# Early-fusion transformer block on one core: image scores without zero products between, patches in two loads, softmax values ahead of linear scores

## The chip, the cores and the metric

The kernel runs on 1 core of one Trainium2 chip. The metric is device time in microseconds for one execution, lower is better. The engines are named as in the profile: PE is TensorE (PEld its weight loads), DVE VectorE, ACT ScalarE, POOL GpSimd, SP SyncE, which here only issues DMAs.

## The reference, cut to what matters

Eight sequences of 64 image tokens and 128 text tokens, width 192, all in float32. Four stages follow one another:

```python
# 1 image: patches (512 tokens x 768) -> 192, layernorm, + sinusoids
x = _layernorm(einsum(patches, patch_w) + patch_b) + pe
identity = x
x = ff(x)                       # 192 -> 768 -> 192, gelu
x = sparse_attn(x)              # windows of 64 tokens, 12 heads of 16
x = x + identity
x = ff(x) + x
# text: word_table[x_txt] + project(domain_table[itok]) + kind + place, layernorm
# 2 h = concat(image, text)     # 8 x 192 tokens x 192
# 3 one block: softmax attention (causal, window 64) and causal linear
#   attention side by side, merged, then an MLP 192 -> 768 -> 192
# 4 mixture of experts: 2 shared and 16 routed experts, top 2
```

In the image attention each of 8 windows has, for each of 12 heads, scores q k^T / 4 (64 x 64), a softmax over the keys, a product with v, and then one projection of all heads (`proj_w`).

## The kernel before, in words

The program is written engine by engine; each engine runs its own list of instructions in order and waits on semaphores that others increment. So the order in each list is written out by hand, and an instruction that waits holds everything behind it on its engine.

**Loads.** SP issues all weight and input loads in one row at the start (L405 to L430): `w_patch` and `patches` (1.5 MB) counted by `ld_patch`, then `ident`, `cols`, `rows` counted by `ld_const`, then those of the text (`ld_txt`), of the image layers (`ld_tok`) and of the attention block (`ld_attn`). POOL loads `ids`, the row numbers of the table gathers (L481), clears some tiles, gathers 8 x 128 rows of `domain_table` (L491), does powers for the layernorms of the patches (L499), and gathers from `word_table`.

**Zero products.** `spare(bank, n)` on PE (L1574) multiplies `zeros` by `ones_sq` n times into a bank that nobody reads: 128 x 192 products with no result, each recorded as two matmul instructions. `WARM` = 18 of them stand ahead of the patch products (L1580), then smaller groups between the steps of the image attention (L1720 to L1745) and in the block.

**Start on PE.** After `spare(7, WARM)` PE waits for `ld_patch` and `ld_const`, and does four tiles of 128 patches (L1565, six products and a bias row each). DVE takes the statistics of each tile, POOL the power, DVE then normalises (`zA`, L1020), adds constants to `pe_tab` after waiting for `ld_tok`, and prepares the one-hot text operands (`t_hot`, L1026 to L1029); PE goes on with the text products.

**Image attention.** The 512 image tokens are four tiles i of 128 (two windows). For each tile: PE `img_scores(i)` into four PSUM banks (banks 0 to 3 for tiles 0, 2, 3, banks 4 to 7 for tile 1; L1682); DVE `less_maximum(i)`: a maximum over keys (L1068) and its subtraction into `pA` (L1071, semaphore `a_sub`); ACT the exponent (L709); PE `img_turn_weights(i)`, six transposes (L1698); ACT copies them to `ptA` (L715, `a_ptc`); PE `img_outputs(i)`, the product with v (L1710); DVE `image_outputs(i)` divides by the sum into `oA` (L1117, L1118, `a_on`); PE `img_turn_outputs(i)`; ACT copies to `aTA` (L721, `a_at`). After the last tile, the projection of all 512 columns: two products of 128 rows (L1749) and two of 64 rows (L1751) into banks 2 and 3, then DVE adds bias and residual into `y1T` (L1152), which the next `tok_up` reads (L1613). Between its steps DVE also runs `norm_apply` (L1096) and `text_norms` (L1046) of the text tokens, and ahead of `y1T` two `norm_statistics` (L1085 to L1091).

**The block.** `step(q, j)` runs for four rounds q (two sequences each) and six units j. In one step PE does, in this order: `linear_values` of the unit before, `turn_weights(u - 1, 0)`, `scores`, `turn_weights(u - 1, 1)`, a first filler (other work of the round: at j = 2 the turn of `z`, at j = 4 a projection), then waits for DVE to have read the scores out of banks 0 and 1, does `linear_scores` (L1858, L1864) into the same banks, a second filler, `soft_values(u - 1)` (L1891, L1896: softmax weights `pts`, copied by ACT at L802, times values), and a third filler (at j = 2 `merge`, whose products are recorded at L1565; at j = 4 `narrow`).

## Time and profile before

| | |
|---|---|
| median of 3 runs | 777.05 us (776.98 to 777.45) |
| the profiled execution | 776.34 us |
| its span | 774.6 us |
| PE busy | 749.2 us (97%) |
| DVE, ACT, POOL busy | 300.1, 240.3, 211.5 us |
| granted TensorE clock | 0.998 of full |

Read it so: the span is nearly all PE, so time can only go where PE is idle, held back, or working on something that has no result. The page lists engines by busy time, the chain follows the work that ended last back to its releasers, the table by stage gives busy time of each engine in a stretch, and the timeline lists instructions in order with the idle time ahead of each in brackets. A row's second number is its duration, or for several merged instructions the time from the first's start to the last's end. `f32` matmuls are recorded as two instructions each.

### The profile page before, as it was taken

The numbers are of one execution on the slowest core, as the hardware profiler recorded it, in microseconds if no ns is written. First come the engines' busy times: TensorE is split into PE (matmuls) and PEld (weight loads), VectorE is DVE, ScalarE is ACT, GpSimd is POOL, SyncE is SP. The second block draws the span as 40 slices with busy tenths as digits, with TensorE's granted clock in tenths as the row PEclk, the third lists the DMA queues.
The fourth block names the chain that finished last, engine by engine and source line by source line (L and its number), as shares of the span: only waits on it lengthen the run. The fifth ranks groups of instructions, "written<-read, shape, count | busy, mean of one in ns | idle before, by whom it ended". The sixth has DMA issues, their size and how long they took to land.

```text
span 774.6 us, 16788 instructions
## 1 busy us (share of the span) xinstructions
PE 749.2 (97%) x6778; PEld 525.3 (68%) x6778; DVE 300.1 (39%) x788; ACT 240.3 (31%) x515; POOL 211.5 (27%) x285
## 2 busy tenths in 40 slices
PE   8999899999999999999999999999999999999996
PEld 7547664666666757566645565498888889888554
DVE  0435566455727645544341572212112112211233
ACT  0212343456455464554324301112222211222110
POOL 5526114562321313310010034311111111111263
PEclk9999999999999999999999999999999999999999
DMA  9600001800000000000000007179999999995132
GB/s 332 229 1 1 3 1 39 309 2 2 2 2 2 2 2 2 2 2 2 1 1 1 1 25 300 52 287 375 354 377 337 362 363 355 352 345 210 31 86 82
DMA packets 31948, 101.36 MB, mean 131 GB/s; under 512 B 4729, under 2 KB 18062, under 8 KB 26384
## 3 DMA queue, kind: packets, MB, share of 16 engines
q1 hardware_dynamic: 21904, 68.91, 24.6%
q0 software_dynamic: 9984, 31.61, 11.0%
q8 instruction: 44, 0.72, 0.4%
q14 instruction: 16, 0.13, 0.1%
HBM read 90.66 MB, written 9.83 MB: 130 GB/s over the span
## 4 chain that ended last, share of the span: by engine, by line
PE 85%; DVE 8%; ACT 2%; issue 2%; DMA 2%; POOL 1%; DVEq 0%; ACTq 0%; POOLq 0%
PE PS L1565 12%; PE PS L2335 9%; PE PS L2198 8%; PE PS L2212 6%; PE PS L2339 5%; PE PS L2200 4%; PE PS L2351 3%; PE PS L2303 2%; PE PS L1874 2%; PE PS L1571 2%; PE PS L2356 2%; PE PS L1858 1%; PE PS L1577 1%; PE PS L1645 1%; DVE sm L1309 1%
## 5 line engine op out<-in xcount | busy, mean ns | idle before, releaser
L1523 DVE TENSOR_TENSOR rh<-rsg,PS 128x768 f32<-128x768 f32 x32 | 30.5, 954 | 158.3 <-ACT rsg L979 158.3
L2335 PE MATMUL PS<-xt,w_rgu 128*128 128x128 f32 x576 | 70.1, 277 | 1.0 <-ACT rsg L979 1.0
L2335 PEld LDWEIGHTS PS<-xt,w_rgu 128*128 128x128 f32 x576 | 67.5, 192 | 3.1 <-issue 3.1
L979 ACT ACTIVATE rsg<-PS 128x768 f32<-128x768 f32 x32 | 25.9, 810 | 132.5 <-PE PS L2339 101.7
L2198 PE MATMUL PS<-X,w_sgu 128*128 128x512 f32 x132 | 64.3, 609 | 0.1
L659 POOL DMA_DIRECT2D y_slots<-ys x32 | 17.6, 549 | 156.8 <-ACT ys L971 156.8
L1565 PE MATMUL PS<-w_rdn,rh 128*128 128x192 f32 x288 | 50.9, 327 | 0.0
L809 ACT ACTIVATE pb<-sm,nm 128x128 f32<-128x128 f32 x144 | 42.2, 371 | 25.0 <-DVE nm L1313 24.9
L1565 PEld LDWEIGHTS PS<-w_rdn,rh 128*128 128x128 f32 x288 | 46.2, 191 | 0.4 <-issue 0.4
L802 ACT ACTIVATE pts<-PS 128x384 f32<-128x384 f32 x48 | 23.5, 489 | 68.8 <-PE PS L1874 68.3
L561 POOL TENSOR_TENSOR rs<-ve,minus_half 128x3 f32<-128x3 f32 x12 | 10.4, 870 | 125.5 <-DVE ve L1239 125.5
L2198 PEld LDWEIGHTS PS<-X,w_sgu 128*128 128x128 f32 x132 | 22.8, 190 | 30.9 <-issue 28.4
L2212 PE MATMUL PS<-w_sdn,gu 128*128 128x192 f32 x240 | 41.3, 328 | 0.0
L2212 PEld LDWEIGHTS PS<-w_sdn,gu 128*128 128x128 f32 x240 | 39.1, 190 | 2.3 <-issue 2.3
L2339 PE MATMUL PS<-xt,w_rgu 64*128 64x128 f32 x576 | 38.6, 281 | 0.0
L923 ACT ACTIVATE sg<-PS 128x512 f32<-128x512 f32 x20 | 11.9, 597 | 83.2 <-PE PS L2200 83.2
L1399 DVE TENSOR_TENSOR gu<-sg,PS 128x512 f32<-128x512 f32 x30 | 20.6, 686 | 43.9 <-ACT sg L923 29.3
L2200 PE MATMUL PS<-X,w_sgu 64*128 64x512 f32 x132 | 37.3, 641 | 0.0
L642 POOL DMA_INDIRECT x_slots<-h_sb,slot x24 | 24.1, 1004 | 45.4 <-DVE slot L1501 31.0
L1309 DVE COPY_PREDICATED sm<-keep,PS 128x640 f32<-128x640 int32 x24 | 21.0, 875 | 39.0 <-issue 38.8
L2339 PEld LDWEIGHTS PS<-xt,w_rgu 64*128 64x128 f32 x576 | 34.0, 188 | 2.9
L1577 PE MATMUL PS<-zeros,ones_sq 128*128 128x192 f32 x124 | 26.1, 354 | 3.4 <-POOL tv L487 3.4
(386 smaller groups left out, 1451.9 us busy)
## 6 DMA issues: line engine op xcount, KB each, us to landing
w_rgu<-in_wgu SPq DMA_DIRECT2D x24, 1152.0 KB, 8.0
w_pgu<-in_wgu SPq DMA_DIRECT2D x16, 1152.0 KB, 8.0
w_rdn<-in_wd POOLq DMA_DIRECT2D x22, 576.0 KB, 6.9
w_pdn<-in_wd POOLq DMA_DIRECT2D x16, 576.0 KB, 6.3
x_slots<-zeros SPq DMA_DIRECT2D x1, 3072.0 KB, 20.2
xs<-x_slots SPq DMA_DIRECT2D x32, 96.0 KB, 4.7
y_slots<-ys POOLq DMA_DIRECT2D x32, 96.0 KB, 6.0
w_sgu<-in_shared_gu SPq DMA_DIRECT2D x2, 1152.0 KB
```

The costliest lines, as they stand in the source:

```text
L642: pool.indirect_dma_start(x_slots, bass.IndirectOffsetOnAxis(ap=slot[:, k, t:t + 1].bitcast(U32), axis=0), h_sb[:, normal_at(t), :], None) ...
L809: e = act.activation(pb[:, u % 2, hh, at], sm[:, hh, at], ACT.Exp, bias=nm[:, hh, t:t + 1])
L979: act.activation(rsg[:, j, :], PS[:, 0:2, :].rearrange("p a b -> p (a b)")[:, 0:FF], ACT.Silu).then_inc(S["r_sg"], 1)
L1309: dve.copy_predicated(sm[:, :, 0:SQ], keep[:, :].rearrange("p (o k) -> p o k", o=1).broadcast_to([128, 2, SQ]), PS[:, 0:2, 0:SQ]).then_inc ...
L1523: dve.tensor_tensor(rh[:, j, :], rsg[:, j, :], PS[:, 2:4, :].rearrange("p a b -> p (a b)")[:, 0:FF], ALU.mult).then_inc(S["r_h"], 1)
L1565: mm = pe.matmul(dst, lhs, rhs, start=(k == 0), stop=(k == len(pairs) - 1))
L1577: pe.matmul(PS[:, bank, 0:D], ones_sq[:, :], zeros[:, :], start=True, stop=True)
L2198: pe.matmul(PS[:, 2 * c + n % 2, :], w_sgu[:, e, c, cols_m], x[:, c, :], start=True, stop=False)
L2200: mm = pe.matmul(PS[:, 2 * c + n % 2, :], w_sgu[REST[c], e, 2, cols_m], x[REST[c], 1 - c, :], start=False, stop=True)
L2212: mm = pe.matmul(PS[:, 5 - t // 2, D * (t % 2):D * (t % 2) + D], product(k, m)[:, 128 * t:128 * t + 128], w_sdn[:, e, m, :], start=(m == 0 ...
L2335: pe.matmul(dst(y, m), w[:, y, 128 * m:128 * m + 128], xt[:, j, y, :], start=(m % 4 == 0), stop=False, skip_group_check=True)
L2339: mm = pe.matmul(dst(y, m), w[REST[y], 2, 128 * m:128 * m + 128], xt[REST[y], j, 1 - y, :], start=False, stop=True, skip_group_check=True)
```

## The change

1. **Loads.** `ids` is issued by SP, first of all, instead of by POOL. `patches` is loaded in two halves: the first behind `w_patch`, the second behind the constants, after SP has waited for `ids` to land; both count on `ld_idx`. PE waits for the second half ahead of patch tile 2.
2. **`WARM`** is 9 instead of 18.
3. **Image attention on PE.** The groups of 5, 4, 1 and 2 zero products ahead of `img_scores(1)`, `img_scores(2)`, `img_outputs(3)` and the last turn are gone; the group of 3 is 2. Groups of 2, 2 and 1 remain.
4. **Image attention on DVE.** `norm_apply` of the first text half moves from between maxima 0 and 1 to behind `image_outputs(1)`; `text_norms(6, 7)` moves from ahead of maximum 1 to behind maximum 2.
5. **Projection in halves.** The 128-row products for the first 256 columns go ahead of `img_outputs(3)`, the 64-row products for them behind it, and the second half behind the last turn.
6. **Block.** At j = 2 and j = 4 of rounds 1 to 3, `soft_values(u - 1)` goes ahead of the wait for the scores' reading and of `linear_scores`.

```diff
-WARM = 18
+WARM = 9
...
         @block.sync
         def _(sp):
-            for dst, name in ((w_patch, "w_patch"), (patches, "patches")):
-                sp.dma_start(dst[:, :, :], a[name]).then_inc(ld_patch, 16)
+            sp.dma_start(ids[:, :, :], a["ids"]).then_inc(ld_idx, 16)
+            sp.dma_start(w_patch[:, :, :], a["w_patch"]).then_inc(ld_patch, 16)
+            sp.dma_start(patches[:, :, 0:NI // 2], a["patches"][:, :, 0:NI // 2]).then_inc(ld_patch, 16)
             for dst, name in ((ident, "ident"), (cols, "cols"), (rows, "rows")):
                 sp.dma_start(dst[:, :], a[name]).then_inc(ld_const, 16)
+            sp.wait_ge(ld_idx, 16)
+            sp.dma_start(patches[:, :, NI // 2:NI], a["patches"][:, :, NI // 2:NI]).then_inc(ld_idx, 16)
...
         @block.gpsimd
         def _(pool):
-            pool.dma_start(ids[:, :, :], a["ids"]).then_inc(ld_idx, 16)
...
             less_maximum(0)
-            norm_apply(in_h, in_acc, first_half, 0, "p_rs1", "p_x")
-            text_norms(6, 7)
             less_next_maximum(1)
             less_next_maximum(2)
+            text_norms(6, 7)
             image_outputs(0)
             less_next_maximum(3)
             image_outputs(1)
+            norm_apply(in_h, in_acc, first_half, 0, "p_rs1", "p_x")
...
             for i in range(IT):
+                if i == IT // 2:
+                    pe.wait_ge(ld_idx, 32)
...
             img_scores(0)
             pe.wait_ge(S["t_rd"], B)
-            spare(7, 5)
             img_scores(1)
-            pe.wait_ge(S["a_sub"], 1)
-            spare(0, 4)
             img_scores(2)
             pe.wait_ge(S["a_sub"], 2)
             img_turn_weights(0)
-            spare(7, 3)
+            spare(7, 2)
...
-            spare(7, 1)
+
+            def img_project(half):
+
+                at = slice(256 * half, 256 * half + 256)
+                for c in range(2):
+                    pe.matmul(PS[:, 2 + c, at], w_tproj[:, c, :], aTA[:, c, at], start=(half == 0), stop=False, skip_group_check=True)
+
+            def img_project_rest(half):
+
+                at = slice(256 * half, 256 * half + 256)
+                return [pe.matmul(PS[:, 2 + c, at], w_tproj[rows_c, 2, :], aTA[rows_c, 1 - c, at], start=False, stop=True,
+                                  skip_group_check=True) for c, rows_c in enumerate(REST)]
+
+            pe.wait_ge(S["a_ptc"], 3)
+            pe.wait_ge(S["a_at"], 2)
+            img_project(0)
             img_outputs(3)
-            pe.wait_ge(S["a_ptc"], IT)
-            spare(4, 2)
+            img_project_rest(0)
             img_turn_outputs(3)
             pe.wait_ge(S["a_at"], IT)
-            for c in range(2):
-                pe.matmul(PS[:, 2 + c, :], w_tproj[:, c, :], aTA[:, c, :], start=True, stop=False, skip_group_check=True)
-            for c, rows_c in enumerate(REST):
-                pe.matmul(PS[:, 2 + c, :], w_tproj[rows_c, 2, :], aTA[rows_c, 1 - c, :], start=False, stop=True, skip_group_check=True
-                          ).then_inc(S["a_pj"], 1)
+            img_project(1)
+            for mm in img_project_rest(1):
+                mm.then_inc(S["a_pj"], 1)
...
+                values_first = q >= 1 and j in (2, 4)
+                if values_first:
+                    soft_values(u - 1)
                 if q < PAIRS:
                     pe.wait_ge(S["ab_read"], TURN["l", q, j])
...
-                if turning:
+                if turning and not values_first:
                     soft_values(u - 1)
```

## Rows read from the trace of the kernel before

**Rows 1.** The page: busy time by engine, and the chain's shares by engine.
```profile
PE 749.2 (97%) x6778; PEld 525.3 (68%) x6778; DVE 300.1 (39%) x788; ACT 240.3 (31%) x515; POOL 211.5 (27%) x285
...
PE 85%; DVE 8%; ACT 2%; issue 2%; DMA 2%; POOL 1%; DVEq 0%; ACTq 0%; POOLq 0%
```

**Rows 2.** Table by stage: stretch, length, busy us (instructions) of PE, PEld, DVE, ACT, POOL.
```profile
0.00:26.00 26.00, 21.80 (x116) 19.66 (x116) 6.20 (x25) 2.68 (x4) 13.88 (x25) 1.00 0.94 351
...
69.00:95.70 26.70, 24.46 (x471) 19.83 (x466) 15.68 (x44) 10.04 (x16) 6.57 (x11) 1.00 0.01 2
...
131.00:380.00 249.00, 240.34 (x3108) 163.24 (x3105) 133.14 (x324) 128.60 (x311) 68.91 (x79) 1.00 0.09 29
```

**Rows 3.** Timeline of 0:12: start, us, engine, line, what [idle before <-releaser].
```profile
1.54 0.70 POOL L481 DMA_DIRECT2D ids<-in_ids  x1 [0.82 <-POOLq L2514]
...
3.41 8.11 PE L1577 MATMUL PS<-zeros,ones_sq 128*128 128x192 f32 x36 [3.41 <-POOL tv L487]
...
9.95 0.24 DVE L1014 TENSOR_SCALAR phi_b<-cols 128x6 f32<-128x6 f32 x1 [9.95 <-DMA rows<-in_rows]
...
11.20 1.98 PEld L1565 LDWEIGHTS PS<-w_patch,patches 128*128 128x128 f32 x12
```

**Rows 4.** Timeline: five zero products of the image attention, their weight loads.
```profile
70.97 1.60 PEld L1577 LDWEIGHTS PS<-zeros,ones_sq 128*128 128x128 f32 x10
```

**Rows 5.** Table by stage, start: the last three columns are clock, DMA share, GB/s.
```profile
2.00:7.43 5.43, 4.02 (x13) 4.02 (x14) 0.00 (x0) 1.28 (x1) 1.30 (x6) 1.00 0.99 361
...
2.00:9.95 7.95, 6.54 (x28) 6.54 (x29) 0.00 (x0) 1.28 (x1) 3.01 (x8) 1.00 0.99 343
11.20:21.90 10.70, 10.70 (x58) 8.91 (x57) 2.09 (x12) 0.00 (x0) 6.61 (x9) 1.00 1.04 412
```

**Rows 6.** DMA issues of 0:60: count, KB each, median us to landing.
```profile
w_patch<-in_w_patch SPq DMA_DIRECT2D x1, 576.0 KB, 3.7
...
dom<-in_domain_table,ids POOLq DMA_INDIRECT x8, 5.7
...
b_ff<-in_b_ff SPq DMA_DIRECT2D x1, 96.0 KB, 9.7
...
ids<-in_ids POOLq DMA_DIRECT2D x1, 8.0 KB, 6.1
```

**Rows 7.** Timeline of 22:27, DVE.
```profile
22.71 1.63 DVE L1020 TENSOR_SCALAR zA<-PS,mv,rs 128x192 f32<-128x192 f32 x4
...
26.03 0.34 DVE L1029 TENSOR_TENSOR w_kind<-w_kind,b_kind 2x192 f32<-2x192 f32 x1
```

**Rows 8.** Timeline of 72:95, image attention.
```profile
72.07 0.96 DVE L1071 TENSOR_TENSOR pA<-PS,mxA 128x768 f32<-128x768 f32 x1
...
75.98 1.75 PE L1682 MATMUL PS<-tk,tq 16*64 16x64 f32 x48
...
79.44 0.67 PEld L1710 LDWEIGHTS PS<-tv,ptA 64*64 64x64 f32 x40 [0.22 <-ACT ptA L715]
...
89.18 0.89 PE L1710 MATMUL PS<-tv,ptA 64*64 64x17 f32 x48 [0.29 <-ACT ptA L715]
...
90.39 0.36 DVE L1118 TENSOR_TENSOR oA<-PS,rcA 128x192 f32<-128x192 f32 x1
90.67 1.13 DVE L1085 BATCH_NORM_STATS2 st_in<-acc 128x6 f32<-128x192 f32 x4
...
91.72 1.99 PE L1749 MATMUL PS<-aTA,w_tproj 128*128 128x512 f32 x4 [0.47 <-ACT aTA L721]
...
94.86 1.41 DVE L1152 SCALAR_TENSOR_TENSOR y1T<-PS,pb,xT 128x512 f32<-128x512 f32 x2 [0.78 <-PE PS L1751]
```

**Rows 9.** Timeline of PE in the block, j = 2 of rounds 1 and 3.
```profile
199.11 0.71 PE L1858 MATMUL PS<-qm,km 32*128 32x128 f32 x8 [0.47 <-DVE sm L1309]
...
200.96 0.59 PE L1565 MATMUL PS<-w_po,aoX 128*128 128x192 f32 x2
...
329.41 0.71 PE L1858 MATMUL PS<-qm,km 32*128 32x128 f32 x8 [0.35 <-DVE sm L1309]
```

## The prediction

> **What bounds the kernel now.** I read the engine busy line first [rows 1]: TensorE (PE) is busy for 97% of the span and carries 85% of the chain that ended last. A change pays only where PE idles, where it multiplies zeros, or where it is held back. The table by stage [rows 2] says where that can be. In 131:380 PE is idle for 249.00 - 240.34 = 8.7 us; after 380 it hardly waits, and the change touches nothing there. Two early stages look full and are not: 0:26 holds 18 zero products ahead of the first patch, and 69:95.7 holds 18 more (5, 4, 3, 2, 1, 1, 2). The change works in these two and in six steps of the attention loop. The loads end long before the image attention, and everything later waits for work of this core or for a load issued after such work, so what is won early should stay won, shifted rigidly.
>
> **Part A, the start (9 zero products, ids and patches early).** PE starts on zeros at 3.41 and on patches at 11.20, with no idle between [rows 3]. The small constants, last in the queue ahead of PE's wait, released VectorE (DVE) at 9.95. So today the zeros decide, and the constants stand 1.25 us behind them.
> - Zeros: 36 matmul instructions took 7.79 us. Later zeros, at the upper clock, take 0.16 us an instruction ([rows 4]: the weight loads of 10 of them in 1.60). 7.79 = 36 x 0.16 + 2.03, so the first 4 us or so ran at half pace (1.2 instead of 2.4 GHz). The 18 instructions removed are warm ones: 18 x 0.16 = 2.9 us. The id load leaves GpSimd (POOL), where it took 0.70 us ahead of the memsets that release PE [rows 3]. The zeros would end at 11.20 - 2.9 - 0.7 = 7.6.
> - Constants: up to 9.95 the DMA moved 7.95 x 343 = 2727 KB; half of the patches (786 KB) now goes behind the constants, leaving 1941 KB, and the old stream had moved 5.43 x 361 = 1960 KB by 7.43 [rows 5]. The id load stands first on SP's queue and costs one issue of 0.4 us like its neighbours: 7.8. Bounds: 7.4 by bytes, 9.95 if the landing doesn't move at all. I take the first patch at **8.0**, so PE gains 11.2 - 8.0 = **3.2 us** (1.25 to 3.8).
> - The new wait on SP: ids must have landed before the second half is issued, and every later load stands behind it. No row has ids alone in front. The 8 KB took 6.1 us among the big loads, the 576 KB of w_patch took 3.7 from 1.01 when first [rows 6]; being smaller, ids land between 2.0 (where the DMA begins) and 4.7. I take 3.3, near the first end. SP is by then still issuing (six issues of 0.4 to 0.7 us), so the wait costs 0 to 0.6. The second half lands near 10 and is needed at 8.0 + 10.7/2 = 13.4 (10.7 us is the stretch of four tiles, the last of [rows 5]). The Trainium skill ("DMA: Bandwidth & Descriptors", Anatomy of one DMA) gives a DMA about 2.0 us plus its bytes over 436 GB/s, an estimate of 3.0 for the landing of ids; the trace has no small first load to set beside it, and the sum would be the same.
> - The 8 row gathers of the domain table start when ids land, at 7.9, are issued until 17.7 and land 5.7 us after issue in the median, 6.6 for the last [rows 6]; PE waited 0.8 us for them at 23.4. They move to 3.3 and land at 18.7 at the latest. Four patch tiles from 8.0 end at 18.7, so the wait is hidden.
> - From the last tile to the text products DVE decides: zA at 22.71 to w_kind's end at 26.37 [rows 7]. That follows the last patch tile and moves with it. ld_tok, awaited by DVE at zA's end (now 24.3, then 21.1), lands with b_ff2 at 9.97 + 9.7 = 19.7 [rows 6]; I allow 0.5 for gathers moved ahead of it. One microsecond of cover is left; without it the gain shrinks one to one.
>
> **Part B, the image attention.** I walked PE, DVE and ScalarE (ACT) through the new order with durations of [rows 4, 8], on the old clock.
> - scores(1) follow scores(0) at 71.05 instead of 72.87 and end at 72.7. DVE's first maximum and subtraction (2 x 0.96) end at 73.03, which frees the bank for scores(2): 73.1 to 74.8, before 77.73. less_next_maximum(1) runs 73.1 to 75.0, as the four norm_apply (1.24 us) and two text_norms (0.66) that stood ahead of it have moved. The first transposes run at 75.1 to 75.9; ptA after 0.82 on ACT; img_outputs(0) at 76.9, before 79.51. From there the ring of 0.82 + 0.82 + 0.14 + 0.89 repeats with the gain of **2.6**; the zero product kept beside each ACT copy fills a wait and costs nothing.
> - The moved pieces: less(2), then text_norms (0.66), end at 77.8, just as output(0) is ready. norm_apply falls at 82.8 to 84.0, in DVE's wait for output(2) at 84.7. Both free; uncovered they would be 1.24 and 0.66. POOL needs text_norms only for statistics 11 us later.
> - Projection in halves: the first half (4 instructions of 256 columns, half of 1.99, 1.0 us) starts at 86.0 and ends at 87.0; img_outputs(3) could have started at 86.6 after its ptA. Costs 0.4. So oA(3), before at 90.39, comes at 88.2 (gain 2.2). The four rest instructions (0.55) and the second turn follow; ACT's aTA ends at 89.5; the second half takes 1.0 + 0.55 instead of 3.1, and the sum is ready at **91.1**, before 94.84 (3.7).
> - What is late next is DVE. After oA(3) it does two norm_statistics, 90.67 to 94.08, and only then y1T, which today still waits 0.78 for PE [rows 8]. New: 88.2 + (94.08 - 90.39) = **91.9**, later than the products. So y1T moves from 94.86 to 91.9, a gain of **2.95 us** (2.2 to 3.7); 0.8 of the split stays hidden under the statistics.
>
> **Part C, softmax values first, at j = 2 and 4 of three rounds.** At j = 2 PE idles 0.47, 0.48 and 0.35 us for DVE's read of the scores, ahead of the linear scores [rows 9]; the values, whose input ACT has copied by 198.34, stand behind them. Put first they start at 198.5 and end at 199.3; linear scores take 1.05 (199.11 to 200.16); merge starts at 200.35 instead of 200.96. Gain 0.6, 0.6 and 0.4, **1.6 us**. DVE's lin product comes 0.25 later with 3 us to spare before its reader. At j = 4 PE doesn't wait and the two pieces trade places at no cost (DVE's lin 0.8 later, covered by the 6 us of `narrow`). Bounds: 0 if pts is late or the gain is lost in DVE's chain, 1.8.
>
> **Sum.** 3.2 + 2.95 + 1.6 = 7.75 us. The profiled execution is 776.34 (span 774.6), so 768.6 there; it stands 0.71 below the median of the runs, 777.05, so **769.3**.
>
> **Rivals.**
> - The constants land no earlier (completions, not bytes, decide; half rows make smaller packets). The first patch is at 9.95, A is 1.25: 777.05 - 1.25 - 2.95 - 1.6 = 771.25. For it: they landed 0.4 behind the whole of the patches, so the order of landing is that of the queue and says nothing of bytes. Against: 343 GB/s of steady traffic before.
> - DVE isn't the end of the image stage (its statistics run closer to PE's chain) and the start is bound by zeros: B 3.7, A 3.6, 768.2.
> - The clock falls once. With fewer zeros, PE has small gaps (0.4 at 72.7, 0.3 at 74.8, 0.3 at 76.6) between 16-row score products. Every row of the page shows the clock granted in full, and the start shows what the lower level costs: 2.03 us in one go. With one such fall 771.3. The Trainium skill ("TensorE: Matmul & The Clock Gate", A second HAM failure mode) says that frequent micro-idles between groups of matmuls make the clock swing between its levels; the trace has gaps of 0.2 to 0.5 around 84 to 92 [rows 8] with unchanged durations after them, which speaks against it.
> - The slower side: PE falls to 1.2 GHz at the first gaps and stays there through the image attention. Its products on the path (4 scores of 1.68, 4 turns of 0.82, 4 outputs of 0.85, projection 3.1: 16.4 us) double: 769.3 + 16.4 = 785.7. It ends slower once more than 7.75 us of such work runs at the lower level. Zero products here are 6 us of 27; the score rows themselves never ran slow beside them.
>
> **How the numbers follow.** Forecast 0.60; late constants 0.13; faster case 0.08; one clock fall 0.09; C gives nothing (770.9) 0.04; clock low throughout 0.03; the edits lose what they win elsewhere (within 0.2%, which is 775.5 to 778.6 and about what a measurement can tell) 0.03. The range takes the first five cases with the bounds: 767.9 to 772.6. Faster 0.94, same 0.03, slower 0.03.
>
> **What would show it.** A: the first L1565 row on patches near 8.0, gathers from 3.3, no wait on the second half at 13.4. B: three score groups within 5.5 us; y1T released by DVE itself and no longer by PE. C: no idle ahead of the linear scores at j = 2, and merge 0.6 earlier after its turn of z. The prediction is wrong if patches start after 9, if zero products or score rows of the image stage take twice as long, or if the span after 380 changes in length.

## The result, and the profile after

The changed kernel takes **773.0 us** (median of 20 runs, 769.89 to 777.58) and the kernel before 776.88 (median of 20, 776.07 to 777.45). The ratio, which is formed from all runs and not from the two medians, is 0.9956 with a 95% interval of 0.9940 to 0.9972. Of all runs in this document one, the 781.67 of `fewer`, is left out of its ratio as a slow run. The changed kernel is faster, as forecast, but by 3.9 us instead of 7.75, and 773.0 lies above the range of 767.9 to 772.6.

The single runs say more than the median. Those of before lie within 1.4 us. Those of the changed kernel stand in three groups, and the mean granted clock of each run orders them. The clocks of these 20 runs of before are not known; the last row has those of its 86 runs beside the experiments.

| runs of the changed kernel | us | mean granted clock |
|---|---|---|
| 10 | 769.9 to 771.3 | 0.993 to 0.994 |
| 3 | 774.7 to 774.9 | 0.987 to 0.988 |
| 7 | 776.0 to 777.6 | 0.982 to 0.984 |
| before, 20 | 776.1 to 777.5 | not known |
| before, 86 beside the experiments | 775.9 to 777.5 | 0.995 to 0.999 |

No run took 773.0: ten are at or below 771.3, ten at or above 774.7, and the median lies in the gap between. The first group by itself is inside the forecast range, so on which side of 772.6 the median falls depends on how many executions are long.

The profiled execution of after took 771.27 (span 769.6) and is one of the first group. Its page, lines that answer to [rows 1] and the row of the clock (PE busy in tenths of a slice stands above it there, both in 40 slices):

```profile
PE 744.1 (97%) x6742; PEld 520.5 (68%) x6742; DVE 300.0 (39%) x788; ACT 240.1 (31%) x515; POOL 211.5 (27%) x284
...
PEclk9998999999999999999999999999999999999999
...
PE 87%; DVE 8%; ACT 2%; issue 1%; DMA 1%; SPq 0%; POOL 0%; DVEq 0%; ACTq 0%
```

There are 36 matmul instructions fewer: 44 of zero products are gone, and the projection in halves has 8 more. The fourth slice has an 8 in the row of the clock. The table by stage opens that slice (stretch, length, busy us and count of PE, PEld, DVE, ACT and POOL, then granted clock, DMA share, GB/s; the first row answers to the second of [rows 2], which had 1.00):

```profile
69.00:95.70 26.70, 23.56 (x398) 18.02 (x393) 18.98 (x54) 9.56 (x15) 4.43 (x7) 0.87 0.01 2
69.00:70.00 1.00, 1.00 (x42) 1.00 (x37) 0.96 (x2) 0.00 (x0) 0.01 (x1) 1.00 0.08 16
70.00:71.00 1.00, 0.33 (x8) 0.19 (x5) 0.97 (x2) 0.08 (x1) 0.00 (x0) 0.65 0.00 0
71.00:72.00 1.00, 1.00 (x19) 1.00 (x21) 0.96 (x2) 0.76 (x1) 0.00 (x0) 0.50 0.00 0
77.00:78.00 1.00, 1.00 (x48) 0.97 (x45) 0.27 (x2) 0.00 (x0) 1.00 (x2) 0.93 0.08 16
```

From 70.31 on, for 6.83 us, TensorE was granted 1.2 instead of 2.4 GHz. The timeline of PE there (start, duration, operation, in brackets the idle time before it and its releaser):

```profile
65.68 1.54 PE L1672 MATMUL PS<-w_tv,y1T 64*64 64x96 f32 x32
...
67.15 3.12 PE L1686 MATMUL PS<-tk,tq 16*64 16x64 f32 x96
...
70.94 2.81 PE L1686 MATMUL PS<-tk,tq 16*64 16x64 f32 x48 [0.67 <-DVE pA L1073]
...
73.69 1.54 PE L1702 MATMUL PS<-ident,pA 128*128 128x128 f32 x6
...
75.02 1.49 PE L1579 MATMUL PS<-zeros,ones_sq 128*128 128x192 f32 x4
...
77.55 1.75 PE L1686 MATMUL PS<-tk,tq 16*64 16x64 f32 x48
...
79.23 0.87 PE L1702 MATMUL PS<-ident,pA 128*128 128x128 f32 x6
...
79.94 0.82 PE L1579 MATMUL PS<-zeros,ones_sq 128*128 128x192 f32 x4
```

The scores(0) and scores(1), 96 instructions on 16 rows, run in one piece behind the image values, as the change wants. The third group of 48 scores takes 2.81 where the fourth takes 1.75, transposes take 1.54 for 0.87, zeros 1.49 for 0.82. In before the same work ran at the second of each pair, and the groups of zero products stood between the scores:

```profile
69.29 1.75 PE L1682 MATMUL PS<-tk,tq 16*64 16x64 f32 x48
70.97 1.89 PE L1577 MATMUL PS<-zeros,ones_sq 128*128 128x192 f32 x10
72.80 1.75 PE L1682 MATMUL PS<-tk,tq 16*64 16x64 f32 x48
74.48 1.57 PE L1577 MATMUL PS<-zeros,ones_sq 128*128 128x192 f32 x8
...
77.66 0.88 PE L1698 MATMUL PS<-ident,pA 128*128 128x128 f32 x6
...
82.66 0.82 PE L1577 MATMUL PS<-zeros,ones_sq 128*128 128x192 f32 x4
```

Where the 5.0 us of the profiled span (774.6 to 769.6) come from, by landmarks in both traces:

| stretch | before | after | gain | forecast |
|---|---|---|---|---|
| start to zA | 22.71 | 20.57 | 2.14 | 3.2 |
| first score to y1T | 25.57 | 24.31 | 1.26 | 2.95 |
| y1T to the first residual | 109.33 | 108.77 | 0.56 | 0.6 |
| first to second residual | 64.52 | 63.97 | 0.55 | 0.6 |
| second to third residual | 65.77 | 65.31 | 0.46 | 0.4 |

All else moved as one piece: from the third residual to the first row of DVE that writes `lg` (the router's scores) it is 99.31 in both, and from the first product of the routed experts to the end 267.5.

### The profile page after: what moved, and what is told of

Its sections match the earlier page's. It is cut to its first block, busy times and chain, and to the rows that moved or that the text cites. A ratio compares the mean times of both kernels' runs of the same rounds, so it can differ in the third digit from the quotient of the medians.

```text
span 769.6 us, 16719 instructions
## 1 busy us (share of the span) xinstructions
PE 744.1 (97%) x6742; PEld 520.5 (68%) x6742; DVE 300.0 (39%) x788; ACT 240.1 (31%) x515; POOL 211.5 (27%) x284
## 2 busy tenths in 40 slices
DMA packets 33484, 101.36 MB, mean 132 GB/s; under 512 B 4873, under 2 KB 19726, under 8 KB 28048
## 4 chain that ended last, share of the span: by engine, by line
PE 87%; DVE 8%; ACT 2%; issue 1%; DMA 1%; SPq 0%; POOL 0%; DVEq 0%; ACTq 0%
PE PS L1567 14%; PE PS L2351 9%; PE PS L2214 8%; PE PS L2228 6%; PE PS L2355 5%; PE PS L2216 4%; PE PS L2367 3%; PE PS L2319 2%; PE PS L1573 2%; PE PS L1887 2%; PE PS L2372 2%; PE PS L1871 1%; PE PS L1649 1%; PE PS L1996 1%; PE PS L2002 1%
## 5 line engine op out<-in xcount | busy, mean ns | idle before, releaser
L2216 PEld LDWEIGHTS PS<-X,w_sgu 64*128 64x128 f32 x132 | 9.9, 184 | 25.0 <-issue 25.0
```

What stands on the lines that cost most here:

```text
L2216: mm = pe.matmul(PS[:, 2 * c + n % 2, :], w_sgu[REST[c], e, 2, cols_m], x[REST[c], 1 - c, :], start=False, stop=True)
```

## Experiments

Beside every group of experiments the kernel before ran on the same chip, with medians of 776.46 to 776.83. "Low stretch" is a stretch in which a trace shows the granted clock at 0.50. Two things are left out of it. Every trace, before's too, ends with 2.5 to 5.5 us at 0.50. And the record of the clock begins at its first change, 5.2 to 9.4 us into the kernel, so the slow start that the prediction works out from 7.79 us of zeros stands as 1.00 in [rows 5]; the mean clock of a run doesn't contain it. "Score to y1T" is the time from the first image score to the first sum y1T: 25.57 before, 24.31 after. Zero products write nothing that is read, so no kernel below leaves any of the computation out.

### The changed kernel again

`again` is the changed kernel unaltered.

> The changed kernel once more, unaltered. In its first profile the granted clock stood at 0.50 from 70.4 to 77.1, in the image attention, and its runs spread from 769.9 to 777.6. Theory (clock): the spread is the number of such stretches at the lower level in the image attention; a run of mean clock 0.993 takes about 770.5, one of 0.984 about 776.5, and a profile of a long run shows 20 us or more at 0.50 between 65 and 110. Rival (something later): long runs have the same time up to 131 and lose 6 us in the expert stage, where DMA is busy; their clock rows would be full in the image stage but for one stretch.

Measured: median 771.0 of 12 runs (769.71 to 777.12), ratio 0.9957 (0.9935 to 0.9980). Seven runs took 769.7 to 771.2 at a clock of 0.993 and above, five 776.2 to 777.1 at 0.982 to 0.984. The median jumps with the number of long executions in the sample; the two groups are the result. Its trace has a low stretch of 6.83 us from 69.29, and there PE was in the middle of the scores, with no idle time before it:

```profile
66.90 3.56 PE L1686 MATMUL PS<-tk,tq 16*64 16x64 f32 x96
70.69 2.81 PE L1686 MATMUL PS<-tk,tq 16*64 16x64 f32 x48 [0.23 <-DVE pA L1073]
```

`again2` is the same kernel in one execution, and it caught a longer execution, 775.03 us.

> The changed kernel once more, for a trace of a long execution. Clock theory: at 776 to 777 its record shows some 20 us at 0.50 in the image stage and up to the second tok_up, instead of 6.8; the stage from the first score to y1T is then 6 us longer than 24.3, and the time after 131 the same as in the short runs. Rival: the 6 us lie after 131.

The table by stage, for the time from score to y1T and for the inside of the low stretch:

```profile
66.92:95.35 28.43, 26.66 (x444) 22.85 (x442) 14.83 (x42) 9.58 (x15) 5.29 (x10) 0.70 0.01 2
71.20:88.10 16.90, 16.90 (x251) 15.28 (x250) 8.15 (x16) 5.63 (x9) 2.39 (x4) 0.50 0.01 2
```

The timeline of PE in it:

```profile
70.72 2.60 PE L1686 MATMUL PS<-tk,tq 16*64 16x64 f32 x48 [0.68 <-DVE pA L1073]
...
77.41 2.81 PE L1686 MATMUL PS<-tk,tq 16*64 16x64 f32 x48
...
82.90 1.48 PE L1714 MATMUL PS<-tv,ptA 64*64 64x17 f32 x48
84.31 1.54 PE L1702 MATMUL PS<-ident,pA 128*128 128x128 f32 x6
```

The low stretch lasts 17.07 us, from 71.10, and PE is busy in every moment of it: at the lower level the image attention no longer waits for DVE or ACT, so every product on the path counts in full, at 1.6 to 1.8 times its length (scores 2.81 for 1.75, transposes 1.54 for 0.87). Score to y1T takes 28.43, that is 4.1 more than in the profiled execution of after and 2.86 more than before. That is the whole difference between a run of 771 and one of 775. The expectation was for a run of 776 to 777, with some 20 us at 0.50; I have no trace of such a run of this kernel. By its mean clock of 0.984 such a run spent (1 - 0.984) x 2 x 775 = 25 us at the lower level, of which 2.5 to 5.5 are the end: an estimate of 19 to 22.

### The three parts alone

`loads` is the kernel before with Part A only:

```diff
-WARM = 18
+WARM = 9
+            sp.dma_start(ids[:, :, :], a["ids"]).then_inc(ld_idx, 16)
 ...
+            sp.wait_ge(ld_idx, 16)
+            sp.dma_start(patches[:, :, NI // 2:NI], a["patches"][:, :, NI // 2:NI]).then_inc(ld_idx, 16)
```

> The kernel before with the change of the loads alone (ids first on SP, patches in halves, 9 zero products at the start). Theory (clock): this part is innocent of the spread: 776.9 - 2.1 = 774.8, within 0.5 from run to run, mean clock 0.997 or so. Rival: the shorter start, or where it puts the chip's windows, makes the clock fall later: runs spread over more than 3 us and the mean clock is under 0.99 in some.

Measured: 773.6 (773.11 to 777.71), ratio 0.9969 (0.9957 to 0.9982). Eight of 12 runs took 773.1 to 773.7, which is 3 us less than before; four took 774.7 to 777.7. zA came at 20.14. Its profiled execution (774.74) has no low stretch in the image attention (25.57, as before) but one of 3.41 us in the attention loop:

```profile
147.80:151.20 3.40, 3.40 (x38) 3.21 (x31) 0.96 (x1) 2.38 (x8) 3.40 (x1) 0.50 0.47 161
```

and in the timeline of PE:

```profile
146.78 0.71 PE L1862 MATMUL PS<-qm,km 32*128 32x128 f32 x8 [0.62 <-DVE sm L1311]
...
149.25 2.51 PE L1579 MATMUL PS<-zeros,ones_sq 128*128 128x192 f32 x8
```

Before ran the same instructions in the same order at full clock, from 149.34 on, eight zeros in 1.57. (These are the eight instructions of four zero products.) So where the clock falls depends also on something that a shift of 2.6 us changes. The rival of the expectation came half true: the runs of Part A alone spread over 4.6 us, with nothing changed in the image attention, though no mean clock is under 0.994. The two longest runs, 777.63 and 777.71 at a mean clock of 0.994, stand 4.2 us above those at 0.997, while a loss of 0.003 of the clock over 775 us accounts for 2.3 us (at most 3.1 with both values rounded off). So the granted clock is not all of it, and no trace shows the rest.

`image` is the kernel before with Part B only (all the edits between img_scores(0) and y1T, and DVE's moved pieces).

> The kernel before with the change of the image attention alone (zero products out, maxima in a row, projection in halves). Theory (clock): here the spread returns: best runs 776.9 - 1.3 = 775.6 with one fall of the clock, others 779 to 782, slower than before, mean clock down to 0.984. Rival (the spread comes from the start): all runs at 776.9 - 3.0 = 773.9, full clock. By the prediction as put on record, too, 773.9.

Measured: 775.38 (774.28 to 781.12), ratio 1.0004 (0.9984 to 1.0024), no change in the mean: eight runs of 774.3 to 775.6 at a clock of 0.992 or 0.993, four of 780.0 to 781.1 at 0.984 to 0.986. The profiled one has a low stretch of 6.83 us from 71.79 and score to y1T 24.23. Part B alone carries the groups of the changed kernel, and alone it wins 1 to 2 us in one group and loses 3.5 to 4.7 in the other. Its fall, too, came among the scores (69.02 to 72.34) with PE busy.

`values` is the kernel before with Part C only:

```diff
+                values_first = q >= 1 and j in (2, 4)
+                if values_first:
+                    soft_values(u - 1)
 ...
-                if turning:
+                if turning and not values_first:
```

> The kernel before with softmax values first at j = 2 and 4 alone. Both theories: 776.9 - 1.6 = 775.3, within 0.5 from run to run; linear scores at j = 2 of rounds 1 to 3 with no idle ahead. If it gives less than 1, the 1.6 seen after the image stage in the changed kernel comes from elsewhere.

Measured: 775.62 (774.93 to 776.11), ratio 0.9985 (0.9976 to 0.9994). The three rounds gained 0.55, 0.55 and 0.42 in the trace. The time of its whole span is no fair measure of that, since its start was late: first patch at 12.31, against 11.36.

### Which work lets the clock fall

`five_back` is the changed kernel with the five zero products before img_scores(1) back:

```diff
             pe.wait_ge(S["t_rd"], B)
+            spare(7, 5)
             img_scores(1)
```

> The changed kernel with the 5 zero products put back between the first and the second group of image scores, nothing else. Theory (thin products): the clock falls after some 3 us in which PE only streams 16-row score products, however busy it is; with full-size zero products between the two groups it stays up. The second maximum starts 1.5 us later than it would without them. 776.5 - 2.3 (start) - 1.5 (image) - 1.5 (block) = 771.2, spread under 1.5, clock full from 60 to 100. Rival (idle gap): the fall comes from the idle 0.5 us ahead of the third group; here that gap closes too, since DVE is done by then, so 771.2 as well. Rival (spread is elsewhere): long runs at 776 to 777 stay.

Measured: 771.36 (four runs of 771.18 to 771.42 at a clock of 0.996, two of 775.1 and 775.2), ratio 0.9949 (0.9929 to 0.9968). The low stretch is shorter, 3.41 us, and later, from 73.96, so the clock was not full from 60 to 100 as the theory wanted, and two runs are long. Score to y1T is 25.10.

`gap_filled` is the changed kernel with two zero products, and their wait for the bank, before img_scores(2):

```diff
+            pe.wait_ge(S["a_sub"], 1)
+            spare(0, 2)
             img_scores(2)
```

> The changed kernel with 2 zero products right ahead of the third group of image scores, in the place where PE idled; groups 1 and 2 stay back to back. Thin products: the clock still falls, as early as before (69 to 71), and long runs stay: best 770.5, worst 777. Idle gap: no fall, full clock from 60 to 100, 776.5 - 2.3 - 2.7 - 1.5 = 770.0 in all runs.

Measured: 775.52 (771.65 to 778.04, eight of 12 above 775), ratio 0.9979 (0.9964 to 0.9994); low stretch of 6.83 us from 71.21. The run doesn't do what its name says. The zeros wait for the same subtraction as the scores, so they stand behind the idle time and don't fill it:

```profile
70.59 1.07 PE L1579 MATMUL PS<-zeros,ones_sq 128*128 128x192 f32 x4 [0.68 <-DVE pA L1073]
```

It shows that two zero products there don't keep the clock, and leaves open whether the 0.68 us of idle time matter. The next run shows that the clock falls without any.

`thin_zeros` is the kernel **before**, with its groups of five and four zero products replaced by 26 and 21 products of the shape of a score (16 rows, 64 columns) on zeros, so that PE is as busy as before and on thin work alone:

```diff
-            spare(7, 5)
+            pe.wait_ge(S["a_v"], 2)
+            thin(4, 26)
 ...
-            spare(0, 4)
+            thin(0, 21)
```

> The kernel before, where the 5 and 4 full-size zero products between the first image score groups (1.82 and 1.50 us) are replaced by 26 and 21 zero products of the shape of the scores (16 rows, 64 x 64; two instructions each, 1.68 us per 24): same place, nearly the same time, PE as busy as before. Thin products: the clock falls at some 70 to 73 all the same, the first score to y1T is 26.5 to 30 instead of 25.57, median 778 or more. Rival (what counts is that PE is busy, or the time of the groups): no fall, 776.5, as the kernel before.

Measured: 779.62 (779.38 to 780.12, all five), ratio 1.0039 (1.0026 to 1.0052). Score to y1T is 28.64. The table by stage; 66.51 is the start of the image values, and 72.70:82.90 lies inside the low stretch:

```profile
66.51:72.69 6.18, 6.18 (x171) 5.94 (x171) 2.17 (x3) 3.15 (x5) 4.56 (x6) 1.00 0.01 4
66.51:79.00 12.49, 12.49 (x304) 12.24 (x302) 6.32 (x11) 4.84 (x7) 6.94 (x10) 0.75 0.01 3
...
72.70:82.90 10.20, 10.20 (x165) 9.65 (x167) 6.06 (x11) 3.23 (x4) 2.38 (x4) 0.50 0.01 2
```

PE had no idle moment in the 6.18 us ahead of the fall, and the clock fell all the same, at 72.69 for 10.24 us. With full-size zero products at the same places, the trace of before shows no fall there. So the clock falls without idle time and without missing busy time, and all five runs are long, at mean clocks of 0.990 to 0.992. What counts here is what PE is busy with: the zero products of 128 rows and 192 columns are what held the clock through the thin scores. The thin ones differ from them in rows, in columns and in the number of weight loads, and which of these decides wasn't tried. Nor does the run show that idle time has no effect where there is some.

`zeros_kept` is the constructive side of it: the changed kernel, its loads, DVE order, halves and Part C, with the groups of five, four and three zero products as they were.

```diff
+            spare(7, 5)
             img_scores(1)
+            pe.wait_ge(S["a_sub"], 1)
+            spare(0, 4)
             img_scores(2)
 ...
-            spare(7, 2)
+            spare(7, 3)
```

> The changed kernel with the groups of 5, 4 and 3 zero products of the image attention as in the kernel before; loads, DVE order, projection in halves and values first stay. Clock theory: no fall in the image stage, no long runs from there; y1T only 0.2 to 0.5 us closer to the scores than before (25.57 to about 25.2), so 776.5 - 2.3 - 0.4 - 1.5 = 772.3, within 1.5. If long runs over 775 stay, they come from the loads or from the block, not from the image attention.

Measured: 772.14 (770.86 to 773.83, six runs), ratio 0.9945 (0.9932 to 0.9957). No long executions of 775 or more. Its trace has no low stretch, at 24.88 from score to y1T:

```profile
66.53:91.41 24.88, 23.22 (x464) 19.65 (x462) 14.83 (x42) 9.80 (x15) 5.27 (x10) 1.00 0.01 3
```

That the clock is always held is not shown. Two of the six runs, 773.54 and 773.83, have a mean clock of 0.993, as low as the first group of after, which by the same estimate is 11 us at the lower level, where the end accounts for 2.5 to 5.5. They have no trace. The kernel before has 0.995 in 18 of 86 runs, an estimate of 8 us, where its one trace has 2.5. So falls are shorter or rarer with the full-size zeros, and not gone.

### What the halves and DVE's order are worth

`whole_proj` is zeros_kept with the projection undivided and the last zero products as in before.

> zeros_kept with the projection undivided and the last three groups of zero products as before. By my working the halves give 3.7 - 2.6 on PE, of which DVE's statistics hide 0.8: this is 0.3 slower than zeros_kept, y1T 25.2 after the first score. Rival: the halves cost as much as they give, no difference under 0.1.

Measured: 773.09 (771.92 to 773.46), ratio 0.9953 (0.9940 to 0.9965). Its trace has no low stretch either, and score to y1T is 25.57, to the hundredth that of before. So with the clock held, the halves are worth 25.57 - 24.88 = 0.69 us (expected 0.3), and the moved pieces of DVE cost and bring nothing.

`sum_first` is zeros_kept with the two sums y1T ahead of the second norm_statistics on DVE.

```diff
-            dve.wait_ge(S["h_txt"], B)
-            norm_statistics(in_h, second_half, "p_ve1")
 ...(the sums y1T)
+            dve.wait_ge(S["h_txt"], B)
+            norm_statistics(in_h, second_half, "p_ve1")
```

> zeros_kept with y1T's two sums ahead of the second norm_statistics on DVE. If DVE is the end of the image stage, y1T comes when the projection is ready, some 0.5 us earlier than the 24.9 us after the first score: median 772.1 - 0.5 = 771.6. If the projection on PE is the end, no change.

Measured: 771.91 (770.73 to 772.34), ratio 0.9933 (0.9920 to 0.9946). DVE is no longer the end, and y1T waits for PE:

```profile
92.60 1.41 DVE L1152 SCALAR_TENSOR_TENSOR y1T<-PS,pb,xT 128x512 f32<-128x512 f32 x2 [1.16 <-PE PS L1756]
```

The trace also has a low stretch of 3.41 us, with all the zero products in place, from 68.27, right behind scores(0), so that the ten instructions of the five zeros took 3.50 instead of 1.89:

```profile
66.49 1.75 PE L1686 MATMUL PS<-tk,tq 16*64 16x64 f32 x48
68.17 3.50 PE L1579 MATMUL PS<-zeros,ones_sq 128*128 128x192 f32 x10
```

`fewer` is sum_first with two zero products before img_scores(2) instead of four.

> sum_first with 2 instead of 4 zero products ahead of the third score group (5, 2, 3 in all). Clock theory: 0.65 us of PE's path gone if the clock stays up, 770.9; if two are not enough, some runs fall and are 2 to 4 us longer. Rival (only the zeros between groups 1 and 2 matter): no falls, all runs within 1.5.

Measured: 774.16 (770.0 to 781.67), ratio 0.9958 (0.9934 to 0.9981), half of the runs below 771.9 and half above 776.4. The profiled one, of the second half, has a low stretch of 17.07 us from 73.07. With two products less, the best runs are 0.7 us lower (770.0 for 770.7) and long ones are there again, 6 of 12 where sum_first has none of 5.

### Do the image values belong to it

The stretch of sum_first began behind the values and one group of scores: the values are thin too (64 columns of weights). Two runs put zeros between them and the scores.

`mid_three` is sum_first with `spare(7, 3)` before img_scores(0).

> sum_first with three full-size zero products added between the image values (64 to 67 us, 64- and 16-row products) and the first group of scores. Theory: what lets the clock fall is an unbroken stretch of narrow products, the values included; in the trace of sum_first the low stretch of 3.41 us began at 68.27, behind exactly that. Three zeros (0.5 us by the four that took 0.82) break it: no low stretch in the image attention, the scores to y1T at about 24.9 (zeros_kept has 24.88 without a low stretch, and the sums ahead of the statistics take up to 0.9 off it), so 24.4 to 24.9 instead of 26.11, 0.5 later at its start; the median 771.0 to 771.9 and the single times within 1.5 us. Rival (the low stretch begins by chance, whatever the products are): a low stretch as often as before, and the zeros add 0.5, 772.4, spread 2 us or more.

Measured: 771.97, ratio 0.9939 (0.9926 to 0.9952), and all five runs between 771.74 and 772.02. No low stretch, 24.48 from score to y1T:

```profile
66.53 1.24 PE L1579 MATMUL PS<-zeros,ones_sq 128*128 128x192 f32 x6
...
67.70 1.75 PE L1686 MATMUL PS<-tk,tq 16*64 16x64 f32 x48
```

The three zero products (six instructions) cost 1.2 us, not the 0.5 that I had put down, and on the whole win it back: the median is that of sum_first and the spread is 0.28 us, the smallest of all kernels here, though of five runs. All five have a mean clock of 0.997 or more. Against zeros_kept, whose trace has no low stretch either, score to y1T is 0.40 shorter, which is what the sums first are worth.

`after_mid` is the changed kernel with `spare(7, 5)` before img_scores(0) and no zeros between or behind the groups.

> The changed kernel with five full-size zero products between the image values and the first group of scores, and none between or behind the score groups, as in the changed kernel. Theory (length of the unbroken narrow stretch decides, values included): the stretch that ran from 64.2 to 70.3 is broken at 67, two groups of scores alone (3.1 us) don't let the clock fall, the long executions of 776 to 777 vanish, y1T 24.3 or sooner after the first score, median 771.5 to 772.3 (0.8 for the zeros). Rival (it is the two groups back to back and the third that follows, the products ahead of them don't matter): the low stretch stays, 6.8 or 17 us, the times stand in the same groups as those of the changed kernel plus 0.8: 771 to 772 and 777 to 778, median above 773.

Measured: 772.4 (771.59 to 778.19), ratio 0.9959 (0.9942 to 0.9975). Nine of 12 runs lie at 771.6 to 772.7 and three at 775.3 to 778.2; after had 10 of 20 above 774.7. The profiled one has a low stretch of 3.41 us from 73.44:

```profile
73.50:76.80 3.30, 3.30 (x25) 2.93 (x19) 3.00 (x5) 1.83 (x3) 0.07 (x1) 0.50 0.00 0
```

So neither expectation held whole. With the thin stretch broken behind the values, the low stretch in the trace is shorter (3.41 for 6.83) and long runs are rarer, and mid_three has no fall where sum_first has one. That speaks for counting the values to the thin stretch and doesn't show it: 3 of 12 against 10 of 20 is little evidence, and the traces are one of each. The three groups of scores that follow are enough to let the clock fall later.

The low stretches together, with the zero products (instructions) ahead of scores(0), (1) and (2):

| kernel | zeros | low stretch in the image attention | score to y1T | runs above 774.5 |
|---|---|---|---|---|
| after | 0, 0, 0 | 6.83 at 70.31; again 6.83 at 69.29; again2 17.07 at 71.10 | 24.31; 24.02; 28.43 | 16 of 33 |
| gap_filled | 0, 0, 4 | 6.83 at 71.21 | 25.44 | 8 of 12 |
| five_back | 0, 10, 0 | 3.41 at 73.96 | 25.10 | 2 of 6 |
| after_mid | 10, 0, 0 | 3.41 at 73.44 | 23.48 | 3 of 12 |
| fewer | 0, 10, 4 | 17.07 at 73.07 | 30.64 | 6 of 12 |
| sum_first | 0, 10, 8 | 3.41 at 68.27 | 26.11 | 0 of 5 |
| zeros_kept | 0, 10, 8 | none | 24.88 | 0 of 6 |
| whole_proj | 0, 10, 8 | none | 25.57 | 0 of 5 |
| mid_three | 6, 10, 8 | none | 24.48 | 0 of 5 |

All of these have the start and the block of after. With both groups of five and four zero products between the scores, none of 21 runs is above 774.5; with fewer or none, 35 of 75. In again, sum_first and fewer the fall came while PE was busy without a gap, as in image and thin_zeros; in after it came as PE fell idle for 0.67 us.

## Why the prediction was wrong

**The clock (the step that failed).** The prediction set the removal of the early zero products of the image attention at a pure gain, and gave a fall of the clock 0.12 in two rivals. It happens in all three executions of the changed kernel that were traced. Of its 32 runs in after and again only two, both of again, reach 0.995, which is the lowest mean clock of before. Two readings led there. First, the rivals spoke of small gaps between the groups, and I weighed them by gaps at 84 to 92 that change no duration in [rows 8]. The gaps were the wrong thing to look at: thin_zeros falls with PE busy throughout. Second, "the score rows themselves never ran slow beside them" was said of rows that all had zero products of 128 rows beside them, so those rows could not speak for scores without. The Trainium skill ("TensorE: Matmul & The Clock Gate", A second HAM failure mode) tells of frequent micro-idles; in thin_zeros there were none in the 6.18 us ahead of the fall, so that rule doesn't account for it.

By size: the rival "falls once" priced one fall at 2.03 us, from the start. In the profiled execution Part B gave 2.95 - 1.26 = 1.7 less than forecast, near that. The rival "low throughout" had 16.4 (its four terms add up to 16.5) and doubled every product, where scores take only 1.6 times as long; the long stretch cost 2.95 + 2.86 = 5.8 against the forecast in again2, because it ends after 17.07 us and covers only part of the products, and because part of the doubled time falls into waits that were there anyway. The median between the two kinds of run gives 773.0. `again`, with the same kernel, has 771.0, which would be inside the range: that would have been luck, since about half of the forecast gain of Part B is missing there as well.

Of the three signs of a wrong prediction one came true, and one nearly: the patches started after 9, at 9.14, and zero products and score rows of the image stage took 1.8 and 1.6 times as long, not quite twice. The three score groups took 6.6 us, not 5.5. The span after 380 didn't change.

**Part A, mis-sized.** Forecast 3.2, measured 2.14 in this trace and 2.4 to 2.9 in the eleven others that have it, all against the one trace of before. The old start itself varies: zA is at 22.4 to 23.7 in its four traces, 22.9 in the mean, and at 20.1 in the mean of the new one. By the means the gain is 2.8, and this pair of traces shows the part at its worst. The term is the landing of the constants. The timeline of the start in after:

```profile
1.00 0.39 SPq L406 DMA_DIRECT2D ids<-in_ids  x1
...
2.18 4.79 PE L1579 MATMUL PS<-zeros,ones_sq 128*128 128x192 f32 x18 [2.18 <-POOL tv L489]
...
3.14 1.08 POOL L493 DMA_INDIRECT dom<-in_domain_table,ids  x1 [1.01 <-DMA ids<-in_ids]
...
9.03 0.20 DVE L1016 TENSOR_SCALAR phi_b<-cols 128x6 f32<-128x6 f32 x1 [9.03 <-DMA rows<-in_rows]
...
9.14 2.19 PE L1567 MATMUL PS<-w_patch,patches 128*128 128x192 f32 x12 [2.17 <-DMA rows<-in_rows]
```

The constants came at 9.03, not 7.8, and 0.92 before the 9.95 of [rows 3]; the first patch was at 9.14 instead of 8.0. (The 11.20 that the prediction counts from is the weight load; the first product of before is at 11.36.) In the eleven other traces the constants came at 8.3 to 8.8. The zeros ended at 6.97, 0.6 earlier than said (they begin at 2.18, 1.23 earlier, where I had counted 0.7), and PE then stood idle for 2.17. The bytes were near (7.03 us at 300 GB/s are 2109 KB, forecast 1941), the rate was not, by the table by stage (last column GB/s):

```profile
2.00:7.43 5.43, 4.79 (x18) 4.49 (x18) 0.00 (x0) 0.92 (x1) 3.51 (x6) 1.00 0.89 277
2.00:9.03 7.03, 4.79 (x18) 4.49 (x18) 0.00 (x1) 0.92 (x2) 4.80 (x7) 1.00 0.94 300
```

The stretch to 7.43 moved 277 GB/s where [rows 5] had 361. The rival on late constants named both candidates, smaller packets of the half rows and completion; the page has 33484 packets for 31948, and 19726 of them under 2 KB for 18062. Early gathers also run in that stretch now. Which of the three takes the rate wasn't tried. This rival was half right: the gain lies between its 1.25 and my 3.2. What I said of ids held: they landed at 3.1 (forecast 3.3). The Trainium skill ("DMA: Bandwidth & Descriptors", Anatomy of one DMA), from which the prediction had an estimate of 3.0, describes loads that GpSimd issues, and this one was SP's, so the nearness confirms little. The gathers run from 3.14, and neither the second half of the patches nor dom was waited for.

**Part B, the rest.** That DVE becomes the end was right, by the timeline of after:

```profile
88.15 1.13 DVE L1087 BATCH_NORM_STATS2 st_in<-acc 128x6 f32<-128x192 f32 x4
...
90.25 0.70 PE L1753 MATMUL PS<-aTA,w_tproj 64*128 64x256 f32 x4
...
91.46 1.41 DVE L1154 SCALAR_TENSOR_TENSOR y1T<-PS,pb,xT 128x512 f32<-128x512 f32 x2
```

y1T follows the statistics with no wait, and its products end 0.5 before. Moved before the statistics, the sum waits for PE (sum_first). The moved text_norms and norm_apply are free, as said. The halves, which I thought hidden but for their cost of 0.4, are worth 0.69 with the clock held. No trace has the whole new order at full clock, which means that the 2.95 itself was never seen. The nearest is after_mid, at 23.48 (a gain of 2.09) with its low stretch of 3.41 us. The five zero products ahead of its first score (1.9 us by their row) lie outside that figure.

**Part C, right.** Forecast 0.6, 0.6 and 0.4; measured 0.56, 0.55 and 0.46 in after and 0.55, 0.55 and 0.42 alone. The rows of the first of them:

```profile
195.16 0.64 PE L1904 MATMUL PS<-pts,va 128*32 128x64 f32 x16
...
195.96 0.71 PE L1871 MATMUL PS<-qm,km 32*128 32x128 f32 x8
...
197.00 0.59 PE L1567 MATMUL PS<-w_po,aoX 128*128 128x192 f32 x2
```

Values first, then the linear scores with no idle time before them, where [rows 9] have 0.47.

**A better version.** sum_first (0.9933, 0.9920 to 0.9946) and mid_three (0.9939, 0.9926 to 0.9952) are as fast as each other; both take Parts A and C, the halves and the sums first, and keep the zero products. The mean of their five runs is 771.6 and 771.9, against 773.3 for after and 773.2 for again. The medians compare badly, since that of again, 771.0, is lower than theirs, and the intervals of the ratios overlap: that they are faster than after on the whole is likely and not shown. What is plain is the spread, 0.28 us in mid_three against 7.7 in after. No such version reaches the best runs of after (769.9), which pay for no zeros and have only a short low stretch.

**Left open.** Why the same kernel has a low stretch of 6.83 us in one execution and 17.07 in another, and why loads falls at 147.78 in work that before did at full clock 2.6 us later. And where zeros_kept and loads lost clock or time in their longest runs. The start varies too: the traces show full clock from 5.18 to 9.42 on, and values, the latest, has the late first patch of 12.31.

## What to carry to other kernels

A product of zeros on a busy path is not waste until the clock has been looked at without it: where the useful work beside it is thin (here 16 rows by 64 columns), it can be what holds 2.4 GHz. Before such products go, look for rows of the same thin work that ran without them, and if there are none, price a fall, from the level that other rows show. And judge such an edit by many runs and their spread: a first look at 771 us would have hidden that half of the executions take 775 to 777.

## What was not expected of the hardware

- TensorE lost its full clock while busy for 100% of the 6.18 us ahead of the fall, on values of 64 columns and on products of 16 rows (thin_zeros), and kept it in before, where 128 x 192 products of nearly equal length stood in between.
- Low stretches lasted 3.41, 6.83, 10.24 or 17.07 us in the traces, and which one an execution of the same kernel got differed (6.83, 6.83 and 17.07 in after, again and again2).
- At the lower level, 48 score products take 2.81 for 1.75, six transposes 1.54 for 0.87, four zero products 1.49 for 0.82.
- An 8 KB load first in SP's queue had landed 2.1 us after its issue at 1.00; the same load issued by POOL among the large ones took 6.1 [rows 6].
